# Four-stage transformer block on one core: the second routing in fewer VectorE operations and another order, the first mixture's down product with the slots on the partitions

## The chip, the cores and the metric

One core of a Trainium2 chip runs the kernel as one program. The metric is the device time of an execution in microseconds (us); of several runs the median counts. The engines are named as in the profile: PE (TensorE, matmuls), PEld (its weight loads), DVE (VectorE), ACT (ScalarE), POOL (GpSimd), SP (SyncE, here only issuing transfers). Every engine works through its own list of instructions in order; semaphores tie the lists together.

## What is computed

```python
x = x + tanh(g_xattn[0]) * L0_attention(ctx, layernorm(x))          # 16 heads of 64
x = x + tanh(g_ffn[0])   * L0_mixture(layernorm(x))                 # first mixture
x = x + tanh(g_xattn[1]) * L1_attention(layernorm(x), ctx, ctx)     # 16 heads of 8
x = x + tanh(g_ffn[1])   * L1_mixture(layernorm(x))                 # second mixture

# first mixture: 8 experts, the best 2 for each row, weights of the two sum to 1
h = gelu(einsum('bsf,efh->bseh', x, W1) + b1)
expert_out = einsum('bseh,ehf->bsef', h, W2) + b2
out = einsum('bsef,bse->bsf', expert_out, selected)

# second mixture: 8 experts, the best 2 by softmax(x @ wg.T), weights divided by their sum
y = einsum('tei,ehi->teh', silu(x @ w1.T) * (x @ w3.T), w2)
out = einsum('te,teh->th', expert_w, y)
```

There are 8192 rows of 128 numbers.

## The kernel before

The rows stay in SBUF as `x_sb`, 64 tiles of 128 rows. Four stages follow one another, with a barrier between them: attention 0 (with the first routing in it), the first mixture (`expert_blocks` with the tag `m0`, then `combine`), attention 1 (with the second routing in it), the second mixture (`m1`, then `combine`).

**Routing.** A routing works through 8 rounds of 8 tiles. For each row it finds the layer norm's factors (the reciprocal root by three Newton steps), normalises, multiplies with the router, picks the two best experts, counts where in each expert's list the row goes, and sends the normalised row, its number and its weight to those two places in HBM (`rows_dram`), by indirect DMAs that POOL issues, 16 a round. In attention 1 this is cut into pieces that are put between the attention's own work.

**Attention 1** takes 16 groups `g` of 512 rows, each in 8 units `u`. In a unit PE makes scores (`a_p_scores`), DVE takes the maximum and subtracts it (`a_negmax`, `a_shifted`, both from PSUM), ACT takes the exponential, PE transposes and multiplies with the values two and three units later (`a_p_expsT`, `a_p_heads`), DVE divides (`a_rsums`, `a_heads`). POOL spreads the keys over the heads (`a_key_heads`, 1 a unit, which can start when the scores two units back are made) and adds a bias once a group. `round_at(g, lag)` says which routing round has a piece in the group: `front` (lag 3) and `late` (lag 5) fall into odd groups, `back` (lag 4) into even ones. In an odd group DVE does `find_slots` and `factors` in u = 0, `factors` and `weigh` in u = 1, `newton_on_vector` and `weigh` in u = 2, `newton_on_vector` in u = 3 and 4: 28 small operations (8 tiles by 1 to 16 numbers on each partition). In an even group it does `take_logits` and `pick` in u = 4 to 6 and `take_places` in u = 7: 15. Each of them waits for the one ahead of it. POOL starts a round's scatters at unit `SENT_FROM`, which is u = 3 of the odd group, one a unit, behind a wait for the round's weights (`payload_complete`). Group numbers run on past 16, so that the last two rounds (6 and 7) are picked, weighed and sent after the attention itself is over.

**A mixture** takes 71 blocks of 256 slots. SP loads a block's rows (130 KB) and its expert's weights (0.5 MB) eight blocks ahead. PE step b: up product of block b in 12 matmuls of 256 columns (weights and rows each split in two fp32r parts by ACT and DVE), transposes of the rows of block b + 2, down product of block b - 1, and in `m0` a fourth thing, transposes of block b - 2. In `m0` the down product has the features on the partitions (`m0x_p_out`, four matmuls of 256 columns, weights stationary); ACT adds the bias (`m0x_outT`), PE transposes back (`m0x_p_back`), DVE multiplies with the row's weight (`m0x_result`), POOL scatters the result one step later. In `m1` the down product has the slots on the partitions (`m1x_p_back`, rows stationary, four matmuls of 128 columns, for half as many hidden features), and ACT multiplies with the weight.

## Time and profile before

| | |
|---|---|
| median of 3 runs | 2264.64 us (2261.79 to 2268.81) |
| the profiled execution | 2249.29 us, of which 2247.5 us is the span from its first to its last instruction |
| PE, PEld busy | 84 %, 76 % of the span |
| DVE, ACT, POOL busy | 66 %, 67 %, 51 % |
| mean granted TensorE clock | 0.922 of full speed (1 is 2.4 GHz, 0.5 is 1.2 GHz) |
| first mixture's blocks | from 1100.3 us to the last scatter at 1370.3 us |
| attention 1, exponentials of its units | 1463.2 to 1917.5 us |
| scatters of the last two routing rounds | 1940.3 to 1981.5 us |

The span is the sum of stages, so a stage's share is read from its own stretch; a busy share over the whole span mixes stages with different limits. The profiled execution was 15.35 us faster than the median of the three unprofiled runs.

### The profile page before, as it was taken

To read this page: it belongs to the slowest core of one execution; us is meant where nothing else is said; L and a number is where in the kernel's file an instruction comes from. 1 tells how busy PE (TensorE), PEld (TensorE's weight loads), DVE (VectorE), ACT (ScalarE), POOL (GpSimd) and SP (SyncE) were. 2 spreads that over 40 slices of the span, in tenths; PEclk is the share of its full clock that TensorE was granted. 3 is DMA by queue.
4 is the path that set the end of the run, shared out by engine and by line. 5 is a ranking of instruction groups with operands and counts; after the bars stand their busy time and mean duration, and the time that the engine had idled before them with its cause. 6 is when DMAs were issued, how large, how long until landed. Compare 5 with 4: busy or idle time off the path is not lost. (4 is left out here: it accounts for less than half of the span.)

```text
span 2247.5 us, 47283 instructions
## 1 busy us (share of the span) xinstructions
PE 1878.7 (84%) x13815; PEld 1706.6 (76%) x13815; DVE 1485.7 (66%) x3722; ACT 1505.0 (67%) x4511; POOL 1147.7 (51%) x1401
## 2 busy tenths in 40 slices
PE   2699999999999999994399992399999998459990
PEld 2599999999999999994299992277777776359980
DVE  3677778787878878774355554267877787536662
ACT  1488888888888888882277771277666665346760
POOL 2233335545454636365356566233455665548884
PEclk9699999999999999997699996699999999579995
DMA  9999910000000000000377765400000000158867
GB/s 188 167 164 163 166 28 12 10 10 14 8 16 6 16 4 19 2 21 19 125 219 220 219 212 150 129 1 1 11 19 19 19 19 19 38 158 245 236 192 227
DMA packets 197805, 197.19 MB, mean 88 GB/s; under 512 B 17902, under 2 KB 168837, under 8 KB 197456
## 3 DMA queue, kind: packets, MB, share of 16 engines
q1 hardware_dynamic: 163120, 152.23, 28.9%
q0 software_dynamic: 17696, 33.89, 4.7%
q10 hardware_dynamic: 16768, 8.39, 1.7%
q8 instruction: 106, 1.74, 0.3%
q14 instruction: 115, 0.94, 0.1%
HBM read 119.20 MB, written 81.29 MB: 89 GB/s over the span
## 5 line engine op out<-in xcount | busy, mean ns | idle before, releaser
L1067 POOL TENSOR_TENSOR a_probs<-a_exps,a_rsums 128x512 f32<-128x512 f32 x256 | 266.1, 1039 | 399.7 <-DVE a_rsums L965 384.8
L938 ACT ACTIVATE a_exps<-a_p_scores,a_negmax 128x128 f32<-128x128 f32 x1024 | 363.9, 377 | 0.9 <-DVE a_negmax L969 0.9
L437 POOL DMA_INDIRECT rows_dram<-a_r_payload,a_r_slots x256 | 257.2, 1005 | 118.8 <-DVE a_r_payload L282 62.2
L823 PE MATMUL a_p_scores<-a_kvT,a_queries 128*128 128x128 f32 x2048 | 270.3, 275 | 0.0
L823 PEld LDWEIGHTS a_p_scores<-a_kvT,a_queries 128*128 128x128 f32 x2048 | 251.1, 191 | 0.0
L974 DVE TENSOR_TENSOR a_probsT_lo<-a_p_probsT,a_probsT_hi 128x512 fp32r<-128x512 f32 x256 | 176.9, 691 | 75.6 <-ACT a_probsT_hi L923 73.9
L1902 POOL TENSOR_TENSOR a_key_heads<-a_keys,a_head_mask 128x512 f32<-128x512 f32 x128 | 133.0, 1040 | 175.2 <-PE a_p_scores L1706 162.4
L938 ACT ACTIVATION_READ_ACCUMULATOR a_exps<-a_p_scores,a_negmax 128x1 f32 x1024 | 220.3, 215 | 0.0
L969 DVE TENSOR_REDUCE a_negmax<-a_p_scores 128x4 f32<-128x512 f32 x256 | 174.4, 681 | 52.9 <-PE a_p_scores L823 46.9
L923 ACT CAST a_probsT_hi<-a_p_probsT 128x512 fp32r<-128x512 f32 x256 | 151.1, 590 | 80.2 <-PE a_p_probsT L832 79.2
L981 DVE TENSOR_TENSOR a_attended_lo<-a_p_attended,a_attended_hi 128x512 fp32r<-128x512 f32 x256 | 176.9, 691 | 4.2 <-ACT a_attended_hi L930 1.7
L930 ACT CAST a_attended_hi<-a_p_attended 128x512 fp32r<-128x512 f32 x256 | 150.9, 589 | 31.3 <-PE a_p_attended L782 6.3
L906 ACT COPY a_queries<-a_p_queries 128x512 f32<-128x512 f32 x256 | 157.1, 614 | 21.7 <-PE a_p_queries L782 21.7
L1481 POOL DMA_INDIRECT pairs_dram<-m0x_result,m0x_targets x142 | 139.4, 982 | 57.6 <-issue 56.2
L1481 POOL DMA_INDIRECT pairs_dram<-m1x_result,m1x_targets x142 | 146.7, 1033 | 33.5 <-issue 23.2
L780 PE MATMUL a_p_queries<-a_latT_hi,score_hi 128*128 128x256 f32 x512 | 148.6, 290 | 8.9 <-issue 5.4
L832 PE MATMUL a_p_probsT<-ident,a_probs 128*128 128x128 f32 x1024 | 153.7, 273 | 0.0
L1727 PE MATMUL a_p_heads<-a_values,a_expsT 128*128 128x34 f32 x1024 | 130.2, 273 | 26.4 <-DVE a_heads L1943 26.2
L1727 PEld LDWEIGHTS a_p_heads<-a_values,a_expsT 128*128 128x128 f32 x1024 | 126.9, 195 | 33.1 <-issue 29.9
L780 PE MATMUL a_p_proj<-a_attended_hi,value_hi 128*128 128x256 f32 x512 | 151.4, 296 | 0.7 <-DVE a_attended_lo L981 0.7
L1822 ACT ACTIVATE a_exps<-a_shifted 128x512 f32<-128x512 f32 x128 | 80.7, 630 | 104.5 <-DVE a_shifted L1928 103.8
L782 PE MATMUL a_p_queries<-a_latT_hi,score_lo 128*128 128x256 f32 x512 | 144.8, 283 | 0.0
(286 smaller groups left out, 5796.5 us busy)
## 6 DMA issues: line engine op xcount, KB each, us to landing
m0x_weights<-m_weights_dram SPq DMA_DIRECT2D x71, 514.5 KB, 3.5
rows_dram<-a_blank SPq DMA_DIRECT2D x64, 520.0 KB, 11.6
m1x_weights<-m_weights_dram SPq DMA_DIRECT2D x71, 384.0 KB, 3.6
m0x_rows<-rows_dram SPq DMA_DIRECT2D x71, 130.0 KB
m1x_rows<-rows_dram SPq DMA_DIRECT2D x71, 130.0 KB
m0c_pairs<-pairs_dram SPq DMA_DIRECT2D x32, 256.0 KB, 4.5
m1c_pairs<-pairs_dram SPq DMA_DIRECT2D x32, 256.0 KB, 6.2
ctx_sb<-in_ctx_dram ACTq DMA_DIRECT2D x8, 512.0 KB
```

The source lines that it names most:

```text
L437: pool.indirect_dma_start(out=self.rows_dram, out_offset=bass.IndirectOffsetOnAxis(ap=self.slots(h)[:, t, k:k + 1], axis=0), in_=self.payl ...
L780: nc.tensor.matmul(o, w_hi, m_hi, start=start, stop=False)
L823: last = nc.tensor.matmul(p_scores[u % 2][:, i, :], queries[:, 4 * half + i, b, :, :], kvT[j][:, b, :, :], start=True, stop=True)
L832: last = nc.tensor.transpose(p_probsT[u % 2][:, i * P:(i + 1) * P], probs[u % 2][:, i, :], ident[:])
L906: nc.scalar.copy(queries[:, c, :, :, :].rearrange("p b h s -> p h b s"), p_queries[:]).then_inc(queries_ready, 1)
L938: last = nc.scalar.activation(exps[u % 2][:, i, :], p_scores[u % 2][:, i, :], ACT.Exp, bias=negmax[u % 2][:, i:i + 1], accum_out=sums[u % ...
L969: nc.vector.tensor_reduce(negmax[u % 2][:], p_scores[u % 2][:], AX.X, ALU.max, negate=True).then_inc(max_ready, 1)
L974: nc.vector.tensor_tensor(probsT_lo[u % 2][:], p_probsT[u % 2][:], probsT_hi[u % 2][:].bitcast(F32), ALU.subtract).then_inc(probsT_lo_read ...
L981: nc.vector.tensor_tensor(attended_lo[:, own, b, :], p_attended[:], attended_hi[:, own, b, :].bitcast(F32), ALU.subtract).then_inc(attende ...
L1067: nc.gpsimd.tensor_tensor(probs[us % 2][:], exps[us % 2][:], rsums[us % 2][:].unsqueeze(2).broadcast_to([P, 4, P]), ALU.mult).then_inc(pro ...
L1481: pool.indirect_dma_start(out=out_dram, out_offset=bass.IndirectOffsetOnAxis(ap=targets[l][:, h:h + 1], axis=0), in_=result[l][:, h, :], i ...
L1727: last = nc.tensor.matmul(p_heads[:, i, :], expsT[uv % 2][:, i, :], values[jv][:, uv, i, :], start=True, stop=True)
```

## The change

Two parts. In attention 1 the class `SecondRouting` takes the place of `StreamedRouting`: a round has 33 small DVE operations where the code before has 43 (19 factors, 14 pick, 4 place, 6 weights). Constants are folded into other operations, the softmax over all eight experts is left out (the two weights are divided by their own sum), the running count of rows by expert is a ninth column of the mask that PE adds up, and the expert's region is added by one more PE matmul. Places are read from PSUM in u = 7 of the even group, weights are made in u = 0 of the odd one, ahead of the factors, and the scatters begin at u = 4. In an odd group 18 small operations are left (3 in u = 0, 5 in u = 1, 3, 3 and 4 behind), in an even one 15 (2, 6, 5 and 2 in u = 4 to 7). PE multiplies with the router ahead of the values product in u = 4.

In `m0` the down product is made as in `m1`: eight matmuls of 128 columns with `m0x_hidden` stationary. There are no transposes back. DVE adds the bias, which lies on all partitions as a row for each expert (`bias_rows`, 0.5 MB, loaded by SP ahead of the first block); which expert's row it takes, it reads from the table into a register in each block (`value_load`). ACT multiplies with the row's weight. The bias of the down product is no longer a column of the weights in HBM, and the nine small transfers that POOL issued for biases are eight.

```diff
+class SecondRouting(StreamedRouting):
+    FACTORS, PICK, PLACE, WEIGHTS = 15, 13, 2, 3
...
+    def factors(self, vec, h):
+        v, tiles = self.nc.vector, slice(self.TILES * h, self.TILES * h + self.TILES)
+        if h >= 1:
+            vec.wait_ge(self.filled, 4 * h)
+        self.factor(vec, h, 1, v.tensor_tensor(self.sums[:], self.stats[:, tiles, 1:3], self.stats[:, tiles, 4:6], ALU.add))
+        self.factor(vec, h, 2, v.tensor_tensor(self.gap[:], self.stats[:, tiles, 1], self.stats[:, tiles, 4], ALU.subtract))
+        self.factor(vec, h, 3, v.scalar_tensor_tensor(self.gap[:], self.gap[:], P / 4.0, self.gap[:], ALU.mult, ALU.mult))
+        self.factor(vec, h, 4, v.scalar_tensor_tensor(self.arg[:], self.gap[:], P * EPS, self.sums[:, :, 1], ALU.add, ALU.add))
+        self.factor(vec, h, 5, v.tensor_scalar(self.root[:].bitcast(I32), self.arg[:].bitcast(I32), -0.5, self.GUESS, ALU.mult, ALU.add))
...
+    def find_slots(self, vec, h):
...
+        placed = self.p_turn[:, 0:T * NEXP].rearrange("p (t e) -> p t e", t=T)
+        self.step(vec, h, "place", 1, v.tensor_tensor(self.spread[:], self.chosen[:], placed.unsqueeze(2).broadcast_to([P, T, 2, NEXP]), ALU.mult))
...
+            self.step(vec, h, "place", 2, v.tensor_reduce(self.slots(h)[:], self.spread[:], AX.X, ALU.add))
+    def weigh(self, vec, h):
...
+        self.step(vec, h, "weights", 1, v.tensor_reduce(self.both[:], self.exps[:], AX.X, ALU.add))
+        self.step(vec, h, "weights", 2, v.reciprocal(self.rboth[:], self.both[:]))
+        self.step(vec, h, "weights", 3, v.scalar_tensor_tensor(self.payload(h)[:, :, :, D + 1], self.exps[:], self.gates[:, self.gate_col:self.gate_col + 1],
+                                                               self.rboth[:].unsqueeze(2).broadcast_to([P, T, 2]), ALU.mult, ALU.mult))
...
-    SENT_FROM = 5 * GU + 3
+    SENT_FROM = 5 * GU + 4
...
                 if late is not None and u == 0:
-                    routing.find_slots(vec, late)
+                    routing.weigh(vec, late)
                 if front is not None:
-                    if u == 0:
+                    if u == 1:
                         vec.wait_ge(stats_written, 2 * (front + 1))
-                    if u in (0, 1):
-                        routing.factors(vec, front, u)
+                        routing.factors(vec, front)
                     if u in (2, 3, 4):
-                        routing.newton_on_vector(vec, front, u - 2)
-                if late is not None and u in (1, 2):
-                    routing.weigh(vec, late, u - 1)
+                        routing.newton_step(vec, front, u - 2)
                 if back is not None:
                     if u == 4:
                         routing.take_logits(vec, back)
-                    if u in (4, 5, 6):
-                        routing.pick(vec, back, u - 4)
+                    if u == 5:
+                        routing.pick_first(vec, back)
+                        routing.find_second(vec, back)
+                    if u == 6:
+                        routing.pick_second(vec, back)
                     if u == 7:
-                        routing.take_places(vec, back)
+                        routing.find_slots(vec, back)
...
+        if not gated:
+            sp.dma_start(bias_rows[:], bias_dram.rearrange("e f -> (e f)").rearrange("(a n) -> a n", a=1).broadcast_to([P, NEXP * D])).then_inc(bias_in, 16)
         over_blocks(sp, steps)
...
+                for h in range(2):
                     for c in range(n_down):
-                        pe.wait_ge(hidden_ready, n_up * (b - 1) + c + 1)
-                        made = nc.tensor.matmul(p_out[k], weights[n][:, (n_up + c) * P:(n_up + c + 1) * P], hidden[k][:, c, :],
+                        made = nc.tensor.matmul(p_back[k][:, h, :], hidden[k][:, c, h * P:(h + 1) * P],
+                                                weights[n][:, (n_up + c) * P:(n_up + c + 1) * P],
                                                 start=c == 0, stop=c == n_down - 1)
-                    made.then_inc(out_made, 1)
-            if exists(b - 2) and not gated:
-                pe.wait_ge(outT_ready, b - 1)
...
+                    whose = vec.value_load(tables["starts"][0:1, bass.ds(b - 1, 1), 1], min_val=0, max_val=(NEXP - 1) * P)
+                    vec.wait_ge(back_made, b)
+                    if exists(b - 3):
+                        vec.wait_ge(result_ready, 2 * (b - 2))
+                    nc.vector.tensor_tensor(added[k][:], p_back[k][:, 0:2, :],
+                                            bias_rows[:, bass.ds(whose, D)].unsqueeze(1).broadcast_to([P, 2, D]), ALU.add).then_inc(added_ready, 1)
```

On PE, at the end of a block of the first mixture, before:

```order
L1371 MATMUL m0x_p_out<-m0x_hidden,m0x_weights 128x256
L1377 REGISTER_ALU
L1379 MATMUL m0x_p_back<-ident,m0x_outT 128x128 x2
L1328 MATMUL m0x_p_up<-m0x_xT_hi,m0x_up_hi 128x256
L1329 MATMUL m0x_p_up<-m0x_xT_lo,m0x_up_hi 128x256
```

and now:

```order
L1500 MATMUL m0x_p_x<-ident,m0x_rows 128x128 x2
L1504 REGISTER_ALU
L1512 MATMUL m0x_p_back<-m0x_weights,m0x_hidden 128x128 x8
L1490 REGISTER_ALU
L1476 MATMUL m0x_p_up<-m0x_xT_hi,m0x_up_hi 128x256
```

The four matmuls of 256 columns (the last of them stands in the first row) and the two transposes behind them have become eight matmuls of 128 columns.

On DVE, from u = 0 of an odd group of attention 1 on, before (`a_r_...` are the routing's tiles):

```order
L1943 TENSOR_TENSOR a_heads<-a_p_heads,a_rsums 64x64 x2
L261 TENSOR_TENSOR a_r_work<-a_r_chosen,a_r_place 128x128
L265 TENSOR_REDUCE a_r_slots<-a_r_work 128x16
L266 TENSOR_TENSOR a_r_before<-a_r_before,a_r_here 128x8
L189 TENSOR_TENSOR a_r_mean<-stats 128x8
L190 TENSOR_TENSOR a_r_gap<-stats 128x8
L191 TENSOR_TENSOR a_r_spread_var<-stats 128x8
L192 TENSOR_SCALAR a_r_mean<-a_r_mean 128x8
L1923 TENSOR_REDUCE a_negmax<-a_p_scores 128x8
L1928 TENSOR_TENSOR a_shifted<-a_p_scores,a_negmax 128x512
```

and now:

```order
L2076 TENSOR_TENSOR a_heads<-a_p_heads,a_rsums 64x64 x2
L529 TENSOR_REDUCE a_r_both<-a_r_exps 128x8
L530 RECIPROCAL a_r_rboth<-a_r_both 128x8
L531 SCALAR_TENSOR_TENSOR a_r_payload<-a_r_exps,gates,a_r_rboth 128x16
L2056 TENSOR_REDUCE a_negmax<-a_p_scores 128x8
L2061 TENSOR_TENSOR a_shifted<-a_p_scores,a_negmax 128x512
L2069 RECIPROCAL a_rsums<-a_p_heads 128x8
L2076 TENSOR_TENSOR a_heads<-a_p_heads,a_rsums 64x64 x2
L469 TENSOR_TENSOR a_r_sums<-stats 128x16
L470 TENSOR_TENSOR a_r_gap<-stats 128x8
L471 SCALAR_TENSOR_TENSOR a_r_gap<-a_r_gap 128x8
L472 SCALAR_TENSOR_TENSOR a_r_arg<-a_r_gap,a_r_sums 128x8
```

Slots and the first factors have left u = 0; the weights stand there, and all five factors stand together behind the next unit's work.

On DVE, from u = 4 of an even group on (`a_negmax` to `a_heads` are the next unit's own work), before:

```order
L226 COPY a_r_lg<-a_p_turn 128x64
L241 TENSOR_REDUCE a_r_first_max<-a_r_lg 128x8
L242 TENSOR_TENSOR a_r_shifted<-a_r_lg,a_r_first_max 128x8x8
L232 SCALAR_TENSOR_TENSOR a_r_work<-a_r_shifted,r_order 128x64
L234 TENSOR_REDUCE a_r_leads<-a_r_work 128x8
L235 TENSOR_TENSOR a_r_chosen<-a_r_work,a_r_leads 128x8x8
L1923 TENSOR_REDUCE a_negmax<-a_p_scores 128x8
L1928 TENSOR_TENSOR a_shifted<-a_p_scores,a_negmax 128x512
L1936 RECIPROCAL a_rsums<-a_p_heads 128x8
L1943 TENSOR_TENSOR a_heads<-a_p_heads,a_rsums 64x64 x2
L1952 TENSOR_TENSOR x_sb<-a_p_turn,x_sb 128x512
L245 SCALAR_TENSOR_TENSOR a_r_work<-a_r_chosen,a_r_shifted 128x64
```

and now:

```order
L489 TENSOR_REDUCE a_r_first_max<-a_p_turn 128x8
L490 TENSOR_TENSOR a_r_below<-a_p_turn,a_r_first_max 128x64
L2056 TENSOR_REDUCE a_negmax<-a_p_scores 128x8
L2061 TENSOR_TENSOR a_shifted<-a_p_scores,a_negmax 128x512
L2069 RECIPROCAL a_rsums<-a_p_heads 128x8
L2076 TENSOR_TENSOR a_heads<-a_p_heads,a_rsums 64x64 x2
L2085 TENSOR_TENSOR x_sb<-a_p_turn,x_sb 128x512
L504 SCALAR_TENSOR_TENSOR a_r_ranked<-a_r_below,r_order 128x64
L506 TENSOR_REDUCE a_r_leads<-a_r_ranked 128x8
L507 TENSOR_TENSOR a_r_chosen<-a_r_ranked,a_r_leads 128x8x8
L497 SCALAR_TENSOR_TENSOR a_r_left<-a_r_chosen,a_r_below 128x64
```

The copy of the logits is gone, and the first pick's three operations have moved behind the next unit's work and behind the addition to `x_sb`.

## Rows read from the trace of the kernel before

**Rows 1.** Busy time by stretch: start:end, us; engines' busy us (instructions); PEclk, DMA, GB/s.
```profile
1104.90:1355.50 250.60, 248.60 (x1650) 231.07 (x1651) 127.74 (x340) 192.21 (x486) 140.84 (x197) 0.99 0.71 217
1100.00:1120.00 20.00, 13.79 (x81) 12.67 (x82) 6.33 (x13) 12.20 (x29) 0.19 (x1) 0.74 0.84 263
1510.90:1535.60 24.70, 24.62 (x165) 19.39 (x164) 17.02 (x46) 16.97 (x35) 9.57 (x9) 1.00 0.00 1
1683.00:1712.20 29.20, 28.01 (x195) 22.14 (x194) 21.41 (x61) 19.78 (x44) 18.80 (x20) 1.00 0.06 20
1712.20:1742.90 30.70, 27.25 (x171) 20.88 (x169) 26.02 (x74) 20.69 (x46) 16.97 (x17) 0.94 0.06 19
1734.90:1738.30 3.40, 3.40 (x13) 2.26 (x12) 0.83 (x4) 3.29 (x10) 0.00 (x0) 0.50 0.09 24
1540.00:1915.00 375.00, 345.43 (x2246) 269.63 (x2247) 299.70 (x839) 249.25 (x546) 209.54 (x213) 0.96 0.05 17
```

**Rows 2.** By tile, the splits of block weights: count, ns min/median/max, first to last start.
```profile
L1393 ACT CAST m0x_up_hi<-m0x_weights x71: 608/610/654, 1104.9 to 1355.5; 128x512 fp32r<-128x512 f32 x71
...
L1393 ACT CAST m1x_up_hi<-m1x_weights x71: 615/617/657, 1993.4 to 2184.7; 128x512 fp32r<-128x512 f32 x71
```

**Rows 3.** Timeline of PE, end of a first-mixture block: start us, us, instruction.
```profile
1205.79 1.89 PE L1371 MATMUL m0x_p_out<-m0x_hidden,m0x_weights 128*128 128x256 f32 x8
1207.52 0.38 PE L1379 MATMUL m0x_p_back<-ident,m0x_outT 128*128 128x128 f32 x2
1207.66 0.36 PE L1328 MATMUL m0x_p_up<-m0x_xT_hi,m0x_up_hi 128*128 128x256 f32 x1
1207.86 0.28 PE L1329 MATMUL m0x_p_up<-m0x_xT_lo,m0x_up_hi 128*128 128x256 f32 x1
```

**Rows 4.** Timeline of PE, end of a second-mixture block.
```profile
2060.91 1.06 PE L1362 MATMUL m1x_p_back<-m1x_weights,m1x_hidden 128*128 128x128 f32 x8
...
2061.92 0.28 PE L1329 MATMUL m1x_p_up<-m1x_xT_lo,m1x_up_hi 128*128 128x256 f32 x1
```

**Rows 5.** Groups by line and shape, 1160 to 1320 us: count, busy us, mean ns, idle before.
```profile
L1428 ACT ACTIVATE m0x_outT<-m0x_p_out,m0x_weights 128x256 f32<-128x256 f32 x45 | 21.4, 475 | 37.4 <-PE m0x_p_out L1371 37.4
```

**Rows 6.** By line, a register load on SP: count, ns min/median/max, first and last start.
```profile
L1316 SPq TENSOR_LOAD <-starts x142: 254/263/491, 1099.3 to 2173.9; - x142
```

**Rows 7.** Timeline, the first mixture's last blocks: last down product but one, last scatter.
```profile
1359.94 1.89 PE L1371 MATMUL m0x_p_out<-m0x_hidden,m0x_weights 128*128 128x256 f32 x8
...
1370.29 0.97 POOL L1481 DMA_INDIRECT pairs_dram<-m0x_result,m0x_targets  x1 [0.30 <-issue]
```

**Rows 8.** Waits, 1683 to 1742.9 us: us in total, times, longest.
```profile
POOL rows_dram L437 <- DVE a_r_payload L282: 6.5, 1, 6.5
...
PE a_p_heads L1727 <- DVE a_heads L1943: 4.3, 4, 1.4
```

**Rows 9.** Timeline of DVE, then POOL, odd group of the second attention.
```profile
1712.85 1.03 DVE L261 TENSOR_TENSOR a_r_work<-a_r_chosen,a_r_place 128x128 f32<-128x128 f32 x1
...
1714.24 0.17 DVE L266 TENSOR_TENSOR a_r_before<-a_r_before,a_r_here 128x8 bf16<-128x8 bf16 x1
1714.44 0.17 DVE L189 TENSOR_TENSOR a_r_mean<-stats 128x8 f32<-128x8 f32 x1
...
1729.24 1.82 DVE L217 SCALAR_TENSOR_TENSOR a_r_recentre<-a_r_mean,a_r_rstd 128x8 f32<-128x8 f32 x1
...
1729.97 1.05 POOL L1902 TENSOR_TENSOR a_key_heads<-a_keys,a_head_mask 128x512 f32<-128x512 f32 x1
```

**Rows 10.** Timeline of DVE, then POOL, behind the second attention's last group.
```profile
1931.07 0.69 DVE L1952 TENSOR_TENSOR x_sb<-a_p_turn,x_sb 128x512 f32<-128x512 f32 x1 [0.99 <-PE a_p_turn L1772]
...
1933.21 0.22 DVE L250 TENSOR_TENSOR a_r_mask<-a_r_chosen 128x64 bf16<-128x64 f32 x1
...
1939.22 0.25 DVE L282 SCALAR_TENSOR_TENSOR a_r_payload<-a_r_soft,gates,a_r_rboth 128x16 f32<-128x16 f32 x1
...
1940.27 0.97 POOL L437 DMA_INDIRECT rows_dram<-a_r_payload,a_r_slots  x1 [13.63 <-DVE a_r_payload L282]
```

More of the change, by code:

```diff
@@ L368, in take_turned @@
         self.nc.scalar.copy(self.xT[:, half * MT:(half + 1) * MT], self.p_turn).then_inc(self.xT_ready, 1)
-    def normalise_on_scalar(self, act, h, k, half):
-        act.wait_ge(self.factor_done, self.FACTORS * (h + 1))
-        if exists(h - self.ring, self.ROUNDS):
-            act.wait_ge(*self.sent_before(h))
-        for t in range(4 * half, 4 * half + 4):
-            last = self.nc.scalar.activation(self.payload(h)[:, t, k, 0:D], self.x_sb[:, self.TILES * h + t, :], ACT.Identity,
-                                             scale=self.rstd[:, t:t + 1], bias=self.recentre[:, t:t + 1])
-        last.then_inc(self.filled, 1)
     def exponents(self, act, h):
@@ L1265, in expert_blocks @@
     hidden = [sb(f"hidden{j}", [P, n_down, BS]) for j in range(2)]
-    outT = [sb(f"outT{j}", [P, BS]) for j in range(2)] if not gated else None
+    bias_rows = sb("bias_rows", [P, NEXP * D]) if not gated else None
+    added = [sb(f"added{j}", [P, 2, D]) for j in range(2)] if not gated else None
     result = [sb(f"result{i}", [P, 2, D]) for i in range(4)]
@@ L1270, in expert_blocks @@
     p_x = ps("p_x", [P, 2 * BS])
-    p_out = [ps(f"p_out{j}", [P, 2 * BS])[:, 0:BS] for j in range(2)] if not gated else None
-    p_back = [ps(f"p_back{j}", [P, 4, D]) for j in range(2 if gated else 1)]
+    p_back = [ps(f"p_back{j}", [P, 4, D]) for j in range(2)]
     rows_in = [sem(f"rows_in{i}") for i in range(RING)]
@@ L1752, in steps @@
                     nc.tensor.matmul(p_turn[:], w_key[:], ctxT[:, :, 0, :], start=True, stop=True).then_inc(keys_made, 1)
+                front, back = round_at(g, 3), round_at(g, 4)
+                if back is not None and u == 4:
+                    if nxt:
+                        pe.wait_ge(keys_ready, g + 2)
+                    pe.wait_ge(stream_ready, streams_done(g - 1))
+                    routing.logits(pe, back)
                 if u in (4, 6) and nxt:
@@ L1787, in steps @@
                     routing.turn(pe, front, u - 6)
-                if back is not None and u == 4:
-                    if nxt:
-                        pe.wait_ge(keys_ready, g + 2)
-                    pe.wait_ge(stream_ready, streams_done(g - 1))
-                    routing.logits(pe, back)
                 if back is not None and u == 7:
@@ L1872, in steps @@
                 if back is not None and u in (3, 5):
[L1873 removed]
+                    routing.normalise(act, back, 1, (u - 3) // 2)
                 if back is not None and u == 6:
```

243 lines of the change are left out of this document (162 added, 81 removed).

## Prediction, made before the changed kernel ran

> **What bounds the kernel now.** I read the busy times by stretch first, because the stages have different limits. In the first mixture PE is busy 248.6 of 250.6 us, ACT 192.2, POOL 140.8, DVE 127.7: PE sets the pace [rows 1]. By the splits of the weights 71 blocks take 70 steps in 1355.5 - 1104.9 = 250.6 us, 3.58 us a block; in the second mixture, with the same two scatters a block on POOL, (2184.7 - 1993.4) / 70 = 2.73 [rows 2]. In attention 1 a group without routing keeps PE busy 24.62 of 24.7 us, an even group with routing 28.01 of 29.2, an odd one 27.25 of 30.7, and there DVE is busy 26.02. From 1540 to 1915 us PE is idle 375 - 345.43 = 29.6 us, and the granted clock is 0.96 on average, so about 4 % of 375, 15 us of work at full speed, is lost to the lower of its two levels (1.2 GHz) [rows 1]. Behind the last group only the rounds 6 and 7 are left, and their scatters start when the weights of round 6 are there.
>
> **First mixture, per block.** The old down product starts at 1205.79, its transposes back at 1207.52, the next block's first up matmul at 1207.66 and its second at 1207.86: 2.07 us, of which the four products of 256 columns take 1.73, the two transposes 0.14 and the first up matmul 0.20 [rows 3]. The new form stands in the second mixture at half the length: from a down product of four matmuls of 128 columns to the second up matmul it is 2061.92 - 2060.91 = 1.01 [rows 4]. Twice the four, with the first up matmul's 0.20 counted once, is 1.82, a gain of 0.25; if the eight cost 1.73, since as many columns stream as before, only the transposes' 0.14 go. The doubled row as it stands, 2.02, leaves 0.05. I take 0.18, between the first two: **71 x 0.18 = 12.8 us** (3.6 to 17.8).
>
> This holds as long as no other engine needs the 3.40 us that are left for a block. ACT: 192.2 / 70 = 2.75, less 0.475 for `m0x_outT` [rows 5], plus two weighings of half as many numbers, at most 0.475 each: 3.23. DVE: 127.7 / 70 = 1.82, in which one addition takes the place of two multiplications of the same numbers in all, plus a register load, which takes 0.26 on SP [rows 6]: 2.1. POOL has the second mixture's 2.73 as a floor. All three hide.
>
> At the stage's start 0.5 MB of bias rows go ahead of the first block: at the 263 GB/s that the opening loads reach [rows 1] 2.0 us (0 to 2.4); nothing covers them, PE has no other work. At its end the last scatter starts 10.35 us behind the last down product but one [rows 7]; now that the weighing is one step nearer, two products of 1.8, an addition, two weighings and two scatters, about 0.7 + 0.7 + 1.3 + 0.5 for waits, follow it: 6.8. I take **-3** for the end (0 to -4). The bias transfer that POOL no longer issues lay in the opening loads and is costed at nothing; uncovered it is one of nine issues, under 1 us. Sum of the stage: -12.8 + 2 - 3 = **-13.8**.
>
> **Attention 1.** PE is what must go on, so only its idle time and its slow stretches can be won. In one even and one odd group it waits 4 times, 4.3 us, for `a_heads` of DVE [rows 8]. DVE is late for two reasons. One is the number of small operations: they start 0.20 apart (1714.24, 1714.44) [rows 9], so the ten that leave an odd group are 2.0 us. The other is a hold: L261 takes 1.03 us, and L217, on 8 numbers, 1.82 where others on 8 numbers take 0.17; it ends at 1731.06, when POOL's `a_key_heads`, 1729.97 + 1.05 = 1731.02, ends [rows 9]. Both read two tiles in SBUF while POOL reads SBUF too. POOL runs into L217 because it has stood 6.5 us at the round's weights [rows 8] and works off what is queued behind (`a_key_heads` and scatters, alternately). Now the weights are made in u = 0 and awaited in u = 4, so POOL should not stand there, and `a_key_heads` should run right behind the scores, when DVE reads PSUM. L261's product now reads the places from PSUM.
>
> The Trainium skill (SBUF — State Buffer, Who interferes with whom) says that a VectorE operation with two SBUF inputs and a GpSimd operation that reads SBUF block each other fully, whichever starts first. The held rows agree. By that rule 15 of the 18 operations left in an odd group can still be held, and it is the meeting in time that decides; were each of the newton steps held once, the sum would be the rival "holds stay" below.
>
> So of PE's 29.6 idle us the six even groups have about 6 x 1.2 = 7 and the odd ones 22. In even groups I expect no gain: four operations leave u = 4, but three come to u = 6 and one to u = 7, where DVE is already late for the next scores. Of the odd groups' 22 I take two thirds, **-15**: u = 0 and u = 1 lose 8 of 16 operations and the hold on L261; u = 3 and 4 keep all theirs and lose holds alone. The odd group's slow stretch, 1734.9 to 1738.3 us at 0.50 [rows 1], begins 4 us behind the hold on L217, which PE has waited out idle; I take a quarter of the 15 us, **-4**. Bounds: -5 if only the waits in u = 0 and 1 go, -33 if all the odd groups' idle and two thirds of the slow time go. Sum: **-19**.
>
> **The tail.** The addition to `x_sb` (L1952) starts at 1931.07, the mask at 1933.21: behind the addition's 0.69 six operations, 0.24 apart. The weights (L282) start at 1939.22, the scatter they free at 1940.27 [rows 10]. Now three operations of the first pick stand behind the addition (+0.72) and PE waits for one more ahead of it (+0.24). Between mask and weights 17 operations leave (nine factors, three of Newton's, three of the weights, the place, the running count) at 0.20: -3.4. So the weights come **2.4 us** earlier (0 to -4), and the 32 scatters behind them, one after the other, start as much earlier.
>
> **Sum.** -13.8 - 19 - 2.4 = -35.2. Against the profiled execution (2247.5 us of span, 2249.3 us in all) that is 2214; that execution was 15.3 us faster than the median of the runs, 2264.6, and I take the gain off the median: **2229 us**.
>
> **Rivals.**
> *Holds stay.* `a_key_heads` still meets the newton steps, or POOL's bias addition does. Then attention 1 gives its lower bound, -5: 2264.6 - 13.8 - 5 - 2.4 = 2243. For it speaks that newton's ten operations are the same and read SBUF twice; against it that POOL's 6.5 us wait, which shifts it, has lost its cause. 0.27.
> *All of the idle goes, with most of the slow time.* 2264.6 - 13.8 - 33 - 2.4 = 2215. For it: in the group without routing PE idles 0.1 us. Against it: DVE keeps 26.0 - 2.0 = 24 us of work in an odd group that would then take 27. 0.14.
> *The mixture stays at 3.58.* Another wait takes the place of PE, for instance for a result buffer whose scatter has not landed. Then only start and end change: 2264.6 + 2 - 3 - 19 - 2.4 = 2242. Against it: the second mixture gets by at 2.73 with as many buffers. 0.07.
> *Slower: the register load holds DVE.* It stands in DVE's list between the padding and the addition, and the splits of the next weights queue behind it, for which PE waits. It decides from 3.40 - 1.82 = 1.58 us on, and each microsecond beyond costs 71 us; at 2.2 us it has eaten the whole gain (0.6 x 71 = 43), at 2.5 us the run is 2229 + 65 = 2294. SP's loads of the same kind take 0.26 [rows 6], a sixth of the threshold. 0.05.
> The Trainium skill (TensorE: Matmul & The Clock Gate, The mechanism, and LDWEIGHTS) says that a weight load overlaps matmuls in flight only if their row groups differ, and gives a load of 128 columns 107 ns; by that the eight loads more per block would add 0.86 us, an estimate of 61 us in all, and 2290. The second mixture's rows, eight records in 1.01 us, do not leave room for it. As a mechanism it is this: eight matmuls must take over 2.07 us for the block to lose, and twice the measured four take 2.02 at most. 0.01.
>
> **How the numbers follow.** The forecast itself has 0.44, the rivals 0.27, 0.14, 0.07, 0.05 and 0.01; 0.02 I leave for a change that is not felt. A measurement of this kernel can tell 0.3 %, 6.8 us: faster is below 2257.8. Faster are forecast and the first three rivals but for a few hundredths in which two of them meet: 0.90. Same 0.04, slower 0.06. The range: the mixture's bounds reach from -3.6 to -17.8 around -12.8 and attention's from -5 to -33; 2212 leaves out the better half of the rival that takes all, 2250 takes in "holds stay" with a small gain per block. The forecast's own range is 2220 to 2238.
>
> **What would show it.** In the changed profile: the first to the last split of block weights 238 us apart, PE without idle there; `m0x_added` free of waits on its own register load; the last scatter of the mixture some 7 us behind the last down product but one. In attention 1, odd groups of 27 to 28 us, no wait of POOL for weights, L217's successor at 0.17, fewer slow stretches. In the tail the first scatter of round 6 some 2.4 us nearer to the last exponential. Wrong it would be if DVE's small operations are held elsewhere, if PE waits in the mixture, or if the unprofiled runs lose their time where the profile does not show it.

## The result, and the profile after

The changed kernel takes 2230.15 us (median of 4 runs, 2224.62 to 2230.52) for 2263.22 before on the same chip (2260.72 to 2268.81). The ratio is 0.9842, 95 % interval 0.982 to 0.9864: 1.6 % less, some 33 us. The profiled execution took 2230.5 us, 18.8 less than that of before. Below, one execution of `weights_behind` (7928.79 us) and one of `eight_results` (2334.54 us, at a mean granted clock of 0.827) lie far above the others of their kernels; ratios and medians leave them out.

Busy time by stretch after the change (columns as in [rows 1]): the first mixture from first to last split, an odd group of attention 1 and the even one behind it, attention 1 from 1540 us on, and a slow stretch, that is one in which TensorE's clock is granted at its lower level (1.2 GHz).

```profile
1111.28:1350.67 239.39, 237.40 (x2054) 236.65 (x2055) 117.53 (x275) 203.16 (x551) 163.72 (x199) 0.99 0.74 226
1703.00:1729.10 26.10, 24.85 (x169) 19.57 (x168) 21.33 (x64) 20.93 (x46) 16.85 (x17) 1.00 0.06 19
1729.10:1760.80 31.70, 30.44 (x197) 23.44 (x196) 21.65 (x61) 19.87 (x44) 18.79 (x20) 0.95 0.06 20
1540.00:1898.00 358.00, 339.29 (x2217) 264.70 (x2217) 269.70 (x764) 243.84 (x532) 207.05 (x210) 0.97 0.05 17
1743.10:1746.60 3.50, 3.50 (x12) 2.42 (x12) 0.43 (x2) 0.85 (x4) 0.04 (x1) 0.51 0.06 19
```

PE still works without pause in the mixture, and a step is 239.39 / 70 = 3.42 us for 3.58. In attention 1 PE is idle 358 - 339.29 = 18.7 us for 29.6. An odd group has gone from 30.7 to 26.1 us, with 1.25 us of PE's idle time for 3.45. An even one reads 31.7 for 29.2, though PE's idle time in it is nearly the same (1.26 for 1.19): a slow stretch (the last row), which lay in the odd group before, now lies in it, and, if the slow stretch is counted at half, some 0.7 us of PE's work has gone from the odd group to the even one. So pairs must be compared: 57.8 us for 59.9.

PE at the end of a mixture block (answers [rows 3]), then the mixture's last down products and its last scatter ([rows 7]):

```profile
1204.74 1.95 PE L1512 MATMUL m0x_p_back<-m0x_weights,m0x_hidden 128*128 128x128 f32 x16
...
1206.65 0.28 PE L1477 MATMUL m0x_p_up<-m0x_xT_lo,m0x_up_hi 128*128 128x256 f32 x1
...
1355.56 3.73 PE L1512 MATMUL m0x_p_back<-m0x_weights,m0x_hidden 128*128 128x128 f32 x32
...
1359.89 0.69 ACT L1559 ACTIVATE m0x_result<-m0x_added,m0x_rows 128x128 f32<-128x128 f32 x2 [1.09 <-DVE m0x_added L1594]
1360.68 0.99 POOL L1615 DMA_INDIRECT pairs_dram<-m0x_result,m0x_targets  x1 [0.16 <-ACT m0x_result L1559]
1361.98 0.97 POOL L1615 DMA_INDIRECT pairs_dram<-m0x_result,m0x_targets  x1 [0.30 <-issue]
1363.26 0.97 POOL L1615 DMA_INDIRECT pairs_dram<-m0x_result,m0x_targets  x1 [0.30 <-issue]
1364.53 0.97 POOL L1615 DMA_INDIRECT pairs_dram<-m0x_result,m0x_targets  x1 [0.30 <-issue]
```

Down product to second up matmul is 1206.65 - 1204.74 = 1.91 us for 2.07. At the end four scatters, 1.28 us apart, follow the last result; from the last down product but one (1355.56, merged with the last) to the last scatter it is 8.97 us for 10.35.

DVE in attention 1 after the change, from u = 5 of an even group into the next odd group, then POOL there ([rows 9]):

```profile
1692.59 0.96 DVE L497 SCALAR_TENSOR_TENSOR a_r_left<-a_r_chosen,a_r_below 128x64 f32<-128x64 f32 x1
...
1696.16 0.62 DVE L504 SCALAR_TENSOR_TENSOR a_r_ranked<-a_r_left,r_order 128x64 f32<-128x64 f32 x1
...
1700.89 0.29 DVE L520 TENSOR_TENSOR a_r_spread<-a_r_chosen,a_p_turn 128x128 f32<-128x128 f32 x1
...
1706.61 0.90 DVE L470 TENSOR_TENSOR a_r_gap<-stats 128x8 f32<-128x8 f32 x1
...
1710.23 0.52 DVE L479 TENSOR_TENSOR a_r_square<-a_r_root 128x8 f32<-128x8 f32 x1
...
1716.70 0.17 DVE L483 SCALAR_TENSOR_TENSOR a_r_recentre<-a_r_sums,a_r_rstd 128x8 f32<-128x8 f32 x1
...
1692.43 1.03 POOL L2035 TENSOR_TENSOR a_key_heads<-a_keys,a_head_mask 128x512 f32<-128x512 f32 x1 [1.17 <-PE a_p_scores L1839]
...
1695.67 1.03 POOL L2035 TENSOR_TENSOR a_key_heads<-a_keys,a_head_mask 128x512 f32<-128x512 f32 x1 [1.04 <-PE a_p_scores L1839]
...
1706.42 1.07 POOL L2035 TENSOR_TENSOR a_key_heads<-a_keys,a_head_mask 128x512 f32<-128x512 f32 x1 [1.09 <-PE a_p_scores L1839]
...
1709.69 1.03 POOL L2035 TENSOR_TENSOR a_key_heads<-a_keys,a_head_mask 128x512 f32<-128x512 f32 x1 [1.04 <-PE a_p_scores L1839]
```

The hold on `a_r_recentre` (1.82) is gone, and the slots' product that read SBUF twice (1.03) is 0.29 from PSUM. But four operations are held beside `a_key_heads` and end 0.02 to 0.09 us behind it: L497 (0.96; free it takes 0.22) and L504 (0.62) in the even group, L470 (0.90) and the first L479 (0.52; both 0.17 when free) in the odd one. In the even group two operations were held before as well, so nothing is won there:

```profile
1699.37 0.85 DVE L235 TENSOR_TENSOR a_r_chosen<-a_r_work,a_r_leads 128x64 f32<-128x64 f32 x1
...
1702.93 0.66 DVE L245 SCALAR_TENSOR_TENSOR a_r_work<-a_r_chosen,a_r_shifted 128x64 f32<-128x64 f32 x1
```

In this odd group the holds come to 1.1 us beyond the free times, for 3.8 before. POOL's list of waits has no wait for `a_r_payload` any more (6.5 us in [rows 8]); PE's waits for `a_heads` are

```profile
PE a_p_heads L1860 <- DVE a_heads L2076: 1.4, 4, 0.6
```

1.4 us for 4.3 in a pair of groups. In the tail ([rows 10]):

```profile
1914.22 0.69 DVE L2085 TENSOR_TENSOR x_sb<-a_p_turn,x_sb 128x512 f32<-128x512 f32 x1 [2.29 <-PE a_p_turn L1911]
...
1919.57 0.25 DVE L531 SCALAR_TENSOR_TENSOR a_r_payload<-a_r_exps,gates,a_r_rboth 128x16 f32<-128x16 f32 x1
...
1920.62 0.97 POOL L413 DMA_INDIRECT rows_dram<-a_r_payload,a_r_slots  x1 [10.99 <-DVE a_r_payload L531]
```

From the addition to the weights it is 5.35 us for 8.15, and from the last exponential (1900.9) to the first scatter 19.7 for 22.8.

### The profile page after: what moved, and what is told of

It reads as the page before. It is cut to its first block and busy times, and to the rows that moved or that the text cites. A ratio compares the mean times of both kernels' runs of the same rounds, so it can differ in the third digit from the quotient of the medians.

```text
span 2228.8 us, 48333 instructions
## 1 busy us (share of the span) xinstructions
PE 1876.1 (84%) x14249; PEld 1721.3 (77%) x14249; DVE 1444.4 (65%) x3573; ACT 1521.0 (68%) x4582; POOL 1169.5 (52%) x1398
## 5 line engine op out<-in xcount | busy, mean ns | idle before, releaser
L1615 POOL DMA_INDIRECT pairs_dram<-m0x_result,m0x_targets x142 | 160.3, 1129 | 55.8 <-issue 53.6
L1615 POOL DMA_INDIRECT pairs_dram<-m1x_result,m1x_targets x142 | 147.1, 1036 | 33.5 <-issue 22.8
L2056 DVE TENSOR_REDUCE a_negmax<-a_p_scores 128x8 f32<-128x512 f32 x128 | 88.5, 692 | 103.3 <-PE a_p_scores L1839 101.5
L929 PE MATMUL a_p_queries<-a_latT_lo,score_hi 128*128 128x256 f32 x512 | 145.3, 284 | 0.0
L929 PE MATMUL a_p_proj<-a_attended_lo,value_hi 128*128 128x256 f32 x512 | 143.1, 280 | 0.0
```

The costliest lines, as they stand in the source:

```text
L929: nc.tensor.matmul(o, w_hi, m_lo, start=False, stop=False)
L1615: pool.indirect_dma_start(out=out_dram, out_offset=bass.IndirectOffsetOnAxis(ap=targets[l][:, h:h + 1], axis=0), in_=result[l][:, h, :], i ...
```

## The experiments

"Attention 1" below is the time from its first to its last exponential in the profiled execution: 454.2 us before, 442.9 after. All ratios are to the kernel before on the same chip. A ratio to the whole cannot tell less than about 5 us apart, so single terms are read from the profiles.

**The two parts by themselves.** One kernel has the new first mixture and the old attention 1, the other the old mixture and the new attention 1.

> Only the first mixture is changed; attention 1 has the routing of before. Theory A (the two parts work apart from each other, and each is worth what the two profiles show for its stage): the first mixture's 70 steps take 239.4 us for 250.6, its start 1.4 more, its end 1.0 less, so -11 us against before (-8 to -14), and attention 1 from first to last exponential stays at 454 +- 3 us. Rival B (the runs of before lose some 14 us more than its profiled execution for a reason that any change of the program takes away, so that the two parts are not additive): -20 or more for this part alone.

> Only attention 1 and its routing are changed; the first mixture is that of before. Theory A (additive, as the profiles show it): attention 1 443 us for 454, the wait for the scatters of round 6 and the scatters 4 us less in all, so -15 us (-12 to -19), and both parts together -26. Rival A2 (the runs of before lose their other time in attention 1, by the lower clock level behind the holds, and the new routing takes that away as well): -22 us or more for this part, and -33 for both. Rival B (not additive): both parts alone sum to more than -40.

The mixture alone: 2248.25 us for 2259.56, ratio 0.9936 (0.9913 to 0.996). The routing alone: 2241.34, ratio 0.9915 (0.9894 to 0.9937). That is -11 and -18 us by the medians, -14 and -19 by the ratios, together about the whole gain: the parts are additive, and rival B falls. The routing's share lies at the upper end of theory A and short of rival A2's -22, which the intervals do not exclude. In the profiles the mixture's 70 steps took 238.9 us; attention 1 took 452.2 us with the old routing and 439.2 with the new one, and the scatters of round 6 began 3.5 us nearer to the last exponential, so -18.5 for the routing against before's profile.

**The bias rows behind the first loads, and no register load.** In the first kernel VectorE's wait for the rows moves along, to ahead of its first addition. The second leaves the register load out and adds the bias of expert 0 to every row.

```diff
-        if not gated:
-            sp.dma_start(bias_rows[:], ...).then_inc(bias_in, 16)          # ahead of the first block
+                if not gated and isinstance(b, int) and b == 1:
+                    sp.dma_start(bias_rows[:], ...).then_inc(bias_in, 16)  # behind the loads of block 1
```

```diff
-                    whose = vec.value_load(tables["starts"][0:1, bass.ds(b - 1, 1), 1], ...)
-                                            bias_rows[:, bass.ds(whose, D)] ...
+                                            bias_rows[:, 0:D] ...
```

> The changed kernel with the bias rows loaded behind the loads of blocks 0 and 1 and not ahead of them; VectorE waits for them ahead of its first addition. Theory: the first loads go out 1.4 us earlier and nothing is late for it, so the first split of block weights comes 10.5 us behind the last scatter of the rows as in before (11.9 now), and the time falls by 1 to 1.5 us, too little for the measurement of the whole but visible in the profile. Rival: the 0.5 MB then delay block 2, PE waits there, and the first to the last split takes 1 to 2 us more than 239.4: no gain.

> The changed kernel without the register load on VectorE: every row of the first mixture gets the bias of expert 0. Theory (PE sets the pace, the load is hidden): first to last split 239.4 +- 0.5 us, no difference in time. Rival (the load holds VectorE and with it the splits of the next weights): 0.1 to 0.3 us less per block, 7 to 20 us less in all.

With the bias rows behind, the first split comes 10.4 us after the last scatter of the rows (11.9 after the change, 10.5 before), and the steps take 239.5 us: the 1.4 us come back. The whole, 2225.53 us at ratio 0.9845 (0.9819 to 0.9871), can't show it. Without the register load the steps take 239.40 us and the ratio is 0.9845 as well: the load is hidden entirely.

**Number against order.** Three kernels complete a table: the new operations with the old order, the old operations with the new order, and the scatters alone moved.

```diff
 # weights_behind (from the changed kernel)
-                if late is not None and u == 0:
+                if late is not None and u == 2:          # behind the first Newton step
                     routing.weigh(vec, late)
-    SENT_FROM = 5 * GU + 4
+    SENT_FROM = 5 * GU + 3
 # order_alone (from the kernel before)
-                if late is not None and u in (1, 2):
-                    routing.weigh(vec, late, u - 1)
+                if late is not None and u in (0, 1):
+                    routing.weigh(vec, late, u)
-    SENT_FROM = 5 * GU + 3
+    SENT_FROM = 5 * GU + 4
 # sent_unit_earlier (from the changed kernel)
-    SENT_FROM = 5 * GU + 4
+    SENT_FROM = 5 * GU + 3
```

> The changed kernel with the order alone undone: the weights are made in u = 2 of the odd group behind the first Newton step, and the scatters begin at u = 3, as before; still 33 operations. Theory H (the order is worth something because POOL stands at the weights, works off what is queued and meets VectorE's operations with two inputs from SBUF): POOL waits 2 to 6 us a round for the weights again, one operation of the Newton steps takes 0.8 to 1.8 us, PE idles 0.5 to 1.5 us more per odd group, attention 1 takes 444 to 450 us (440.6 mean of the four profiles with the new routing), so 4 to 9 us of the gain go. Rival N (the number of operations alone): attention 1 440 to 442.5 us.

> The kernel before with the order alone of the new one: its 43 operations stay, the six of the weights come one unit earlier (u = 0 and 1 of the odd group), the scatters begin one unit later (u = 4); the first mixture is the old one. Theory H (POOL's standing at the weights causes the holds on the Newton steps): POOL does not wait for weights, the last operation of the Newton steps takes 0.17 us for 1.82, and attention 1 takes 444 to 449 us (453.2 mean of the two profiles with the old routing), so half of the gain comes without one operation less. Rival N (the number of operations decides): 451 to 455 us.

> The changed kernel with the scatters one unit earlier, as before (from u = 3 on), the weights still in u = 0. Theory (the weights are made three units ahead either way): no wait of POOL for weights, attention 1 440 to 442 us and the scatters of round 6 where they are, no difference. Rival (the unit later is what keeps POOL from standing): a wait of POOL in each round and 3 us or more in attention 1.

| attention 1, us (profiles) | old order | new order |
|---|---|---|
| 43 operations | 454.2, 452.2 | 453.9 |
| 33 operations | 446.8 | 442.9, 439.2, 440.8, 439.5, 439.7 |

The new order on the old operations gives no time (2260.87 us, ratio 0.9989, 0.9964 to 1.0014). On the new operations it gives 6 us. The scatters a unit later are worth nothing (439.9; ratio 0.9859, 0.9836 to 0.9883). With the old order restored (ratio 0.9892, 0.9872 to 0.9913) POOL stands at the weights again and the hold on the last of the Newton operations is back as it was; a wait, then POOL, then DVE:

```profile
POOL rows_dram L413 <- DVE a_r_payload L531: 4.2, 1, 4.2
```

```profile
1711.89 1.00 POOL L413 DMA_INDIRECT rows_dram<-a_r_payload,a_r_slots  x1 [4.23 <-DVE a_r_payload L531]
...
1717.62 1.01 POOL L413 DMA_INDIRECT rows_dram<-a_r_payload,a_r_slots  x1 [0.17 <-issue]
1718.65 1.05 POOL L2035 TENSOR_TENSOR a_key_heads<-a_keys,a_head_mask 128x512 f32<-128x512 f32 x1
...
1717.92 1.82 DVE L483 SCALAR_TENSOR_TENSOR a_r_recentre<-a_r_sums,a_r_rstd 128x8 f32<-128x8 f32 x1
```

That looked like theory H. The old operations in the new order speak against it: POOL does not wait for weights there, and yet no time is won. In three of the six rounds two other operations, which read SBUF twice, are held in u = 0 of the odd group, and PE waits 3.1 us at once:

```profile
1721.82 1.04 DVE L261 TENSOR_TENSOR a_r_work<-a_r_chosen,a_r_place 128x128 f32<-128x128 f32 x1
...
1724.73 0.97 DVE L274 TENSOR_TENSOR a_r_soft<-a_r_exps,a_r_rsums 128x16 f32<-128x16 f32 x1
```

In later rounds they are free, and PE's idle time does fall. Attention 1 from first to last exponential, before and with the order alone:

```profile
1463.20:1917.50 454.30, 422.05 (x2744) 328.74 (x2745) 353.22 (x975) 303.75 (x657) 241.78 (x243) 0.97 0.04 14
1472.10:1926.00 453.90, 428.04 (x2745) 335.00 (x2746) 348.94 (x976) 305.03 (x657) 241.88 (x244) 0.95 0.04 14
```

PE is idle 25.9 us for 32.2, but the slow stretches add up to 44.4 us for 27.3 (23.2 in the other profile with the old routing), and the clock took back what the waits gave. Why they are longer there is not shown.

**POOL's standing taken away with the weights left late.** As `weights_behind`, but `SENT_FROM = 5 * GU + 5`.

> The weights in u = 2 of the odd group as in the run with the order undone (446.8 us in attention 1, POOL 4.2 us at the weights each round), but the scatters begin at u = 5, two units later than there. Theory H (it is POOL's standing that makes the holds, not the place of the three operations): no wait of POOL for weights, the last of the Newton steps at 0.17 us for 1.82, attention 1 440 to 443 us. Rival (the three operations are the harm where they stand): 445 to 448 us.

Theory H falls: attention 1 takes 446.6 us (ratio 0.9892, 0.9867 to 0.9917). POOL waits for weights once in the whole stage (0.8 us), `a_r_recentre` takes 0.17, and PE is idle 2.6 us in most odd groups, more than the 1.9 with POOL standing. The holds have moved on; DVE, then POOL:

```profile
1705.94 0.98 DVE L473 TENSOR_SCALAR a_r_root<-a_r_arg 128x8 int32<-128x8 int32 x1
...
1709.23 0.97 DVE L480 SCALAR_TENSOR_TENSOR a_r_square<-a_r_square,a_r_arg 128x8 f32<-128x8 f32 x1
...
1710.87 1.83 DVE L531 SCALAR_TENSOR_TENSOR a_r_payload<-a_r_exps,gates,a_r_rboth 128x16 f32<-128x16 f32 x1
...
1705.86 1.03 POOL L2035 TENSOR_TENSOR a_key_heads<-a_keys,a_head_mask 128x512 f32<-128x512 f32 x1 [1.08 <-PE a_p_scores L1839]
1709.13 1.03 POOL L2035 TENSOR_TENSOR a_key_heads<-a_keys,a_head_mask 128x512 f32<-128x512 f32 x1 [1.07 <-PE a_p_scores L1839]
1710.33 1.01 POOL L413 DMA_INDIRECT rows_dram<-a_r_payload,a_r_slots  x1 [0.16 <-issue]
1711.36 1.28 POOL L2024 TENSOR_TENSOR x_sb<-x_sb,a_b_out 128x512 f32<-128x512 f32 x1
```

Each held operation ends 0.03 to 0.06 us behind the POOL operation beside it.

**Ten small operations put back.** Five copies of 8 numbers in u = 0 and five in u = 1 of the odd group of the changed kernel, the first time bare, the second time each with a wait for its own end, as the routing's operations have.

```diff
+    def five_more(self, vec, done, part):
+        for i in range(5 * part, 5 * part + 5):
+            self.nc.vector.tensor_scalar(self.more[:, i, :], self.ident[:, 0:self.TILES], 1.0, None, ALU.mult).then_inc(self.more_done, 1)
+            vec.wait_ge(self.more_done, done + i % 5 + 1)    # second time only
```

> The changed kernel with ten small operations more per odd group on VectorE, five in u = 0 and five in u = 1, each a copy of 8 numbers that reads one tile of SBUF (its result is used by nothing). Theory N (in u = 0 and 1 VectorE works without a pause and PE waits for it): ten at 0.20 us are 2.0 us an odd group, PE idles 1 to 2 us more there, and attention 1 takes 448 to 454 us for 440.6. Rival H (only held operations matter, small ones are hidden in VectorE's 3.2 idle us of an odd group): 440 to 443 us.

> As the run with ten more operations, but each of the ten is followed by a wait for its own end, as each operation of the routing is; without it they start 0.07 us apart and the ten cost VectorE 0.8 us and not 2.0. Theory N (a small operation costs VectorE 0.20 us through the wait, and PE pays for it where VectorE works without a pause): PE idles 0.6 to 1.5 us more per odd group than in the changed kernel (1.15), attention 1 takes 446 to 454 us for 440.6. Rival H2 (what decides is only which operation meets POOL): attention 1 below 444 us.

Bare, five take 0.46 to 0.49 us together: attention 1 446.2, PE 1.5 us idle in an odd group for 1.25, ratio 0.9879 (0.9858 to 0.99). That run did not test its theory, since it added 0.95 us and not 2.0, and the holds around it shifted (`a_r_gap` from 0.90 to 0.17, `a_r_sums` from 0.18 to 0.58). With the waits five take 1.0 to 1.2 us; the second of the two fences is that run:

```profile
1707.16 0.49 DVE L478 TENSOR_SCALAR a_r_more<-ident 128x8 f32<-128x8 f32 x5
```

```profile
1706.65 1.20 DVE L478 TENSOR_SCALAR a_r_more<-ident 128x8 f32<-128x8 f32 x5
...
1710.98 0.99 DVE L478 TENSOR_SCALAR a_r_more<-ident 128x8 f32<-128x8 f32 x5
```

Attention 1 takes 450.5 us, PE is idle 2.4 us in an odd group, and the ratio is 0.9859 (0.9839 to 0.9878; 2236.69 us for 2266.64). That is theory N in the profile: ten operations in these two places cost 8 to 10 us of the stage, of which PE's idle time, 27.2 us for 20.6 to 21.4 in the five kernels of the table, explains some 6. The whole does not confirm it: kernels with the same order and without the ten have ratios of 0.9842 to 0.9859.

**Six operations into idle time.** In u = 4 of the even group DVE waits 3.3 us for the next scores; the first pick and the search for the second are moved there (with the bias rows behind the first loads).

```diff
                     if u == 4:
                         routing.take_logits(vec, back)
-                    if u == 5:
                         routing.pick_first(vec, back)
                         routing.find_second(vec, back)
```

> The changed kernel with the bias rows behind the first loads, and on VectorE the first pick and the search for the second (six operations, 1.5 us) moved from u = 5 to u = 4 of the even group, behind the two that read the logits. There VectorE stands idle for 3.3 us in the profile, and at u = 5 and 6 it is late for PE (0.27 + 0.56 + 0.25 us of PE's idle time a round). Theory: the six are free in u = 4, the product that is held for 0.95 us goes back to 0.22, PE idles 0.5 to 1 us less per even group, attention 1 436 to 438.5 us for 440.6. Rival (the idle time in u = 4 is only there because PE is slow in it, or the next scores are late then): 440 us or more.

2206.25 us (2201.31 to 2210.69), ratio 0.9747 (0.972 to 0.9773): 0.010 below the same kernel without the move (0.9845), the best of all. Attention 1 takes 422.4 us. DVE in u = 4, then busy time of an even and an odd group and of the stage:

```profile
1681.24 0.23 DVE L497 SCALAR_TENSOR_TENSOR a_r_left<-a_r_chosen,a_r_below 128x64 f32<-128x64 f32 x1
...
1682.10 0.69 DVE L2056 TENSOR_REDUCE a_negmax<-a_p_scores 128x8 f32<-128x512 f32 x1
```

```profile
1672.43:1700.30 27.87, 27.78 (x193) 21.75 (x192) 22.16 (x65) 19.85 (x45) 18.00 (x19) 1.00 0.07 23
1700.30:1726.50 26.20, 25.19 (x172) 20.00 (x171) 19.93 (x59) 21.11 (x47) 17.63 (x17) 1.00 0.06 19
1540.00:1878.00 338.00, 327.83 (x2222) 258.33 (x2221) 263.79 (x766) 245.02 (x532) 205.27 (x209) 0.99 0.06 18
```

And an even and an odd group without a slow stretch in `bias_behind`, the same kernel without the move:

```profile
1554.70:1584.70 30.00, 28.76 (x205) 22.87 (x203) 21.61 (x61) 20.47 (x45) 10.68 (x12) 1.00 0.00 1
1584.70:1610.80 26.10, 24.86 (x163) 19.05 (x161) 21.32 (x64) 20.34 (x44) 13.95 (x14) 1.00 0.04 15
```

The even group has lost PE's idle time (0.1 us for 1.2); L497, L504 and L470 are at 0.23, 0.23 and 0.17, while L469 (`a_r_sums`) is now held to 0.92; and the slow stretches before the end of the stage are two (6.8 us) where the same kernel without the move has five (17.1). The direction was right, the size (2 to 4 us) far too small: idle time gives 8.4 us (355 - 336.42 = 18.6 without the move, from 1540 to 1895, to 10.2), the clock (17.1 - 6.8) / 2 = 5, and of the other 5 some 4 are busy time of PE, 27.78 + 25.19 = 53.0 us in a pair of groups for 28.76 + 24.86 = 53.6, six times. What makes PE's work that much shorter is not shown.

**The second mixture.** Its steps varied from 191.3 to 197.9 us between profiles in which its code is the same, and ScalarE waited for scatters there. The kernel with the bias rows behind the first loads gets eight result, target and padding buffers for four:

```diff
+    KEPT = 8 if gated else 4
-    result = [sb(f"result{i}", [P, 2, D]) for i in range(4)]
+    result = [sb(f"result{i}", [P, 2, D]) for i in range(KEPT)]
```

> The kernel with the bias rows behind the first loads, and in the second mixture eight result buffers (with eight each of targets and padding) for four. In the profiles so far the second mixture's 70 steps take between 191.3 and 197.9 us, 2.73 to 2.83 a step, although its code never changed, and ScalarE waits in 45 to 54 of them for a scatter of four blocks before to land. Theory (that wait sets the pace above POOL's two scatters of 1.27): with eight buffers the wait goes, a step takes 2.56 to 2.62 us, the 70 steps 179 to 184 us, and the whole falls by 10 to 14 us. Rival (the DMA queues work off scatters, rows and weights no faster, so the landing is only later): 190 us or more, no difference.

2225.10 us, ratio 0.9857 (0.9828 to 0.9885): nothing measurable. The waits for scatters are gone, and the 70 steps take 187.7 us (2154.1 - 1966.4), less than in any other profile; then it is the rows that are late:

```profile
PE m1x_p_x L1501 <- DMA m1x_rows<-rows_dram: 5.9, 8, 1.2
```

Both theories were half right.

## Why the prediction was right, point by point

The mechanisms of both parts held: PE went on without pause in the mixture with a shorter block, and its idle time in odd groups and the tail fell. The total (2229 forecast, 2230.15 measured) hit closer than its terms, and that is luck: by the profiles the terms come to some 28 us (10.8, 13, 3.1 and 0.9) for the 35.2 forecast, while the runs fell by 33.

- **First mixture, per block**: -0.18 forecast, -0.16 measured (3.42 for 3.58; -11.2 us over 70 steps, -12.8 forecast). The eight matmuls take 1.91 us to the second up matmul, between my two first bounds. No other engine took PE's place.
- **The weight loads**: the rival by the Trainium skill (TensorE: Matmul & The Clock Gate) needed more than 2.07 us for the eight; the trace has 1.91. In this kernel the loads that came with the new form (16 load records a block for 8 and the transposes' 2) did not cost the page's 107 ns each: over the 70 steps PEld is busy 236.65 us while PE is busy 237.40 of 239.39.
- **Start**: +2.0 forecast, +1.4 measured, and the kernel with the rows loaded later gives it back.
- **End**: -3 forecast, -1.0 measured. I counted two scatters behind the last down product. There are four, for two blocks, and they follow at 1.28 us each: the end is POOL's queue, not the chain from PE. Stage: -13.8 forecast, -10.8 in the profile (265.2 us for 275.9 from the last scatter of the rows to that of the results), -11 to -14 for this part alone.
- **Attention 1**: -19 forecast; about -13 over the profiles (440.4 us, mean of five with the new routing in the new order; 453.2, of two with the old). The idle term was mis-sized. The 22 us that I gave to odd groups were there: 1.6 from 1540 us on in the first, 15.1 in the next five and 6.1 in the last. But half of them went, and not two thirds: 1.4, 6.2 and 3.7 are left, 11.3 in all. In each of the five, four waits of 0.25 to 0.38 us are left; in the last group L481 is held 1.91 us and PE waits 1.8 us at once. All idle time together fell by 10.9 us for the 15 forecast. That even groups win nothing (1.2 us of idle time each, 1.1 before) was right.
- **The clock, -4**: the size was near, its reason wrong. I tied the slow stretch to the hold on L217, which PE waited out. Before, the five slow stretches from 1540 to 1905 us each began 2.9 to 3.2 us behind the start of a wait of PE of 1.0 to 1.4 us. That hold is gone, and slow stretches are still there: 17.1 to 23.9 us in the five profiles with the new routing, 27.3 and 23.2 in the two with the old one, by the means (25.3 - 18.5) / 2 = 3 us won. After the change five of the six begin in u = 4 of even groups, with no idle time of PE over 0.1 us in the 10 us ahead, some 58 us apart (1743.2, 1801.2, 1859.2). What sets these off is not shown; most were gone when DVE was no longer late in even groups.
- **The holds**: that POOL would not stand was right. That `a_key_heads` would then run while DVE reads PSUM was wrong: it met other operations. Of "holds stay" (0.27) the mechanism was half true, at a lower price, since the operations held are fewer.
- **Number**: ten operations at 0.20 us in u = 0 and 1; putting ten back cost 8 to 10 us in the one profile of it. Order without number took 6 us off PE's idle time and gave no time.
- **Tail**: -2.4 forecast, -2.8 to -3.1 measured, and the 32 scatters themselves 0.9 less in the changed kernel's profile.
- **Taking the gain off the median**: the profile of before was a lucky execution. Its attention 0, which the change leaves alone, took 927.9 us from first to last exponential; the 13 other profiles have 931.5 to 935.3, the one after 932.9:

```profile
L938 ACT ACTIVATE a_exps<-a_p_scores,a_negmax x1024: 357/374/537, 93.6 to 1021.5; 128x128 f32<-128x128 f32 x171
```

```profile
L1086 ACT ACTIVATE a_exps<-a_p_scores,a_negmax x1024: 359/374/552, 93.5 to 1026.4; 128x128 f32<-128x128 f32 x171
```

So 5 us of the gap between the profiles' -18.8 and the medians' -33 are accounted for. Of the rest the runs show only that the mean granted clock of before's profile, 0.922, is the highest that any of its executions had (0.911 to 0.922, most of them under 0.918), while the changed kernel's runs have 0.919 to 0.923; in which stage the others lose it stays open. One place shows in `mixture_alone`, which has the old routing: there the lower level began 2.7 us ahead of the last exponential, and the first scatter of round 6 came 26.9 us behind it, for 22.8 in before's profile.

## What to carry to other kernels

Before counting what a shorter chain of small operations saves, ask which operation of another engine it will then meet: moving work removes one hold and makes the next, and what can be relied on is work put where its engine stands idle anyway. What share of an idle time a change will take is to be asked wait by wait; two thirds as a guess was half. Idle time that goes can also come back as a lower clock, so the two are to be read together. And the end of a pipelined stage belongs to the queue that empties last; count what is still in it.

## What the runs showed of the hardware

- The operations held beside POOL are not only those with two inputs from SBUF. L473, a TENSOR_SCALAR with one input of 8 numbers, takes 0.98 us beside `a_key_heads` and 0.17 elsewhere. The Trainium skill (SBUF — State Buffer, Who interferes with whom) names, besides two SBUF inputs, copies, casts and `tensor_scalar` in a mode that takes both of VectorE's port pairs as operations that contend with GpSimd; the hold on L473 (0.98 us) fits that, but no run shows whether L473 ran in such a mode.
- L531 was held 1.83 us although it began 0.49 us ahead of POOL's addition, during a scatter; L507 and L512, also small, ran at 0.23 each during a scatter (1696.86 to 1697.87) that no POOL operation followed at once. In `weights_behind` the held operation (1717.92) began during a scatter too, with `a_key_heads` right behind it. Whether a POOL operation that is queued already holds DVE, the runs leave open.
- Small DVE operations of 8 numbers start 0.07 us apart if none waits, and 0.20 apart if each waits for the one before: two thirds of their price is the wait.
